# Second layer norm's rows made on ScalarE (scale and bias per row) instead of VectorE

## What was changed

The four VectorE operations per chunk, (x - mean) * rstd, are taken out. VectorE makes one more small tensor, shift = -mean * rstd, for all 32 tiles at once. ScalarE then makes each tile as Identity(rstd * x + shift), with the scale and the bias read per row. It does chunk 0 ahead of its loop, and in step `it` it normalises chunk `it + 1` before it copies chunk `it` out. ScalarE's loop of two steps per turn is written out as eight steps. TensorE, SyncE and GpSimd are not edited; they wait on the same semaphores as before.

```diff
+        shift = sb("shift1", [P, NT])
...
+            nc.vector.scalar_tensor_tensor(shift[:], mean[:], -1.0, rstd[:], ALU.mult, ALU.mult).then_inc(shift_ready, 1)
             for it in range(NC_):
-                for t in range(CH):
-                    n = it * CH + t
-                    last = nc.vector.tensor_scalar(xn[:, n, :], core.x[:, n, :], mean[:, n:n + 1], rstd[:, n:n + 1], ALU.subtract, ALU.mult)
-                last.then_inc(norm_done, 1)
                 if it > 0:
                     low_part(it - 1)
                 if it > 1:
...
         def _(act):
+            act.wait_ge(shift_ready, 1)
+
+            def normalise(it):
+
+                for t in range(CH):
+                    n = it * CH + t
+                    last = nc.scalar.activation(xn[:, n, :], core.x[:, n, :], ACT.Identity, bias=shift[:, n:n + 1], scale=rstd[:, n:n + 1])
+                last.then_inc(norm_done, 1)
+
+            normalise(0)
+
             def step(it, u):
+                if it + 1 < NC_:
+                    normalise(it + 1)
                 act.wait_ge(turned, it + 1)
                 nc.scalar.activation(m.xT[:, bass.ds(it * (CH * P), CH * P)], bT[u][:], ACT.Copy).then_inc(xs_ready, 1)
                 nc.scalar.activation(m.xh[:, bass.ds(it * (CH * P), CH * P)], bT[u][:], ACT.Copy).then_inc(xh_out, 1)
-            steps(act, NC_, step)
+            for it in range(NC_):
+                step(it, it % 2)
```

More of the change, by code:

```diff
@@ L849, in norm1_router @@
         (w_in, wraw_in, w_other, w_scaled, w_high, w_low, pool_own, own, norm_done, turned, xs_ready, xh_out, xl_out, logits_done,
-         logits_out, xn_stored, first_stage) = sems(
+         logits_out, xn_stored, first_stage, shift_ready) = sems(
             nc, ctx, "w1_in wraw_in w_other w_scaled w_high w_low pool_own1 own1 norm_done1 turned1 xs_ready1 xh_out xl_out logits_done1 "
-            "logits_out1 xn_stored first_stage")
+            "logits_out1 xn_stored first_stage shift_ready1")
         parts = ((0, m.wqh, m.wql, -float(D1) ** -0.5), (1, m.wkh, m.wkl, 1.0))
```

## What the kernel has to compute

```python
def _layernorm(x, axis=-1, eps=1e-05):
    m = jnp.mean(x, axis=axis, keepdims=True)
    v = jnp.var(x, axis=axis, keepdims=True)
    return (x - m) / jnp.sqrt(v + eps)
...
x = x + attn0(xn) + ffn0(xn)          # first layer: local attention, top-2 experts
xn = _layernorm(x, axis=-1)           # the norm of this case: 4096 rows of 128
x = x + attn1(xn) + ffn1(xn)          # second layer: causal attention, 16 heads of 64; top-2 of 8 SwiGLU experts
# inside ffn1, the router:
logits = xf @ router_w.T + expert_bias
rw, sel = jax.lax.top_k(logits, 2)
```

## Where the time went without the edit

| what | before |
|---|---|
| median of three runs | 1830.6 us |
| profiled execution: its time, its span | 1829.09 us, 1827.1 us |
| TensorE busy over the span | 1704.0 us (93%) |
| VectorE busy over the span | 1428.4 us (78%) |
| ScalarE busy over the span | 1164.4 us (64%) |
| GpSimd busy over the span | 272.6 us (15%) |
| `norm1_router`: first operation on VectorE to the first of the next stage there | 432.98 to 468.34 us |
| VectorE's normalising (L930), 32 tiles | 13.8 us, mean 521 ns, 325 shortest, 2495 longest |
| ScalarE's copies of one chunk (L947, L948), 128x512 | 597 ns and 591 ns mean |
| granted TensorE clock from 435 to 485 us | 0.50 |

### Its profile

How to read it: one execution, slowest core, us unless ns; L and a number is a source line. 1 busy time by engine, 2 the same in 40 slices (tenths; PEclk the granted TensorE clock), 3 DMA queues, 4 the chain that set the end, 5 groups by cost and what they waited for, 6 DMA issues and landing times. The chain is left out here.

```text
span 1827.1 us, 49057 instructions
## 1 busy us (share of the span) xinstructions
PE 1704.0 (93%) x15940; PEld 1268.5 (69%) x15941; DVE 1428.4 (78%) x3546; ACT 1164.4 (64%) x3365; POOL 272.6 (15%) x506
## 2 busy tenths in 40 slices
PE   5888999996799999999999999999999999989997
PEld 2446777775577777777777777777777777677775
DVE  5888999998688888888887887888888888644445
ACT  1116999995366766766766776776677677533441
POOL 2223222222001001001001001001001001002561
PEclk9998999997699999999999999999999999989999
DMA  2007000002101001001001001001001001031225
GB/s 65 1 0 112 1 0 0 0 0 76 64 24 48 24 23 46 23 23 46 23 23 46 23 23 46 23 23 45 24 23 43 26 23 40 1 99 46 72 67 153
DMA packets 78964, 67.10 MB, mean 37 GB/s; under 512 B 15289, under 2 KB 67138, under 8 KB 78914
## 3 DMA queue, kind: packets, MB, share of 16 engines
q1 hardware_dynamic: 74562, 57.42, 10.7%
q0 software_dynamic: 4352, 9.05, 1.4%
HBM read 22.25 MB, written 18.25 MB: 22 GB/s over the span
## 5 line engine op out<-in xcount | busy, mean ns | idle before, releaser
L1356 DVE TENSOR_REDUCE smin<-psum 128x1 f32<-128x768 f32 (+7 forms) x512 | 368.8, 752 | 112.5 <-PE psum L1180 109.5
L1472 ACT ACTIVATE prob_long<-psum,smin 128x1024 f32<-128x1024 f32 (+3 forms) x256 | 243.9, 954 | 143.4 <-DVE smin L1356 143.2
L1196 PE MATMUL psum<-ident,prob_long 128*128 128x128 f32 x1664 | 236.5, 277 | 9.7 <-ACT probT_short L1481 9.3
L663 ACT ACTIVATE prob<-psum,smin 128x128 f32<-128x128 f32 x512 | 225.1, 755 | 24.3 <-DVE smin L598 23.8
L1196 PEld LDWEIGHTS psum<-ident,prob_long 128*128 128x128 f32 x1664 | 184.7, 141 | 37.8 <-issue 32.2
L1481 ACT ACTIVATE probT_long<-psum 128x512 f32<-128x512 f32 x256 | 152.4, 595 | 87.5 <-PE psum L1196 85.4
L1214 PE MATMUL psum<-probT_long,v 128*64 128x256 f32 (+1 forms) x1792 | 207.8, 371 | 0.0
L663 ACT ACTIVATION_READ_ACCUMULATOR prob<-psum,smin 128x1 f32 x512 | 205.7, 596 | 0.0
L1365 DVE TENSOR_SCALAR prob_long<-prob_long,recip 128x1024 f32<-128x1024 f32 (+3 forms) x256 | 170.9, 668 | 9.1
L1214 PEld LDWEIGHTS psum<-probT_long,v 128*64 128x64 f32 x1792 | 121.6, 136 | 62.2 <-issue 16.3
L1177 PE MATMUL psum<-kh,qh 64*128 64x512 f32 (+3 forms) x768 | 158.6, 403 | 5.4 <-issue 3.0
(11 more groups left out here) (247 smaller groups left out, 3632.9 us busy)
## 6 DMA issues: line engine op xcount, KB each, us to landing
xsb<-xT SPq DMA_DIRECT2D x33, 512.0 KB, 3.1
ws<-wqk SPq DMA_DIRECT2D x33, 256.0 KB, 2.3
rows_of_slots<-zero SPq DMA_DIRECT2D x9, 528.0 KB, 7.9
xg<-rows_of_slots SPq DMA_DIRECT2D x18, 264.0 KB, 2.7
rows<-rows_of_tokens SPq DMA_DIRECT2D x64, 64.0 KB, 1.9
yg<-results_of_tokens SPq DMA_DIRECT2D x16, 256.0 KB, 4.2
rows_of_tokens<-xn SPq DMA_DIRECT2D x8, 256.0 KB, 2.3
out_x<-x SPq DMA_DIRECT2D x8, 256.0 KB, 2.8
```

Of the source, the lines that this page charges most:

```text
L663: last = nc.scalar.activation(prob[:, h, :], bS[g][:, (h % Q4) * P:(h % Q4 + 1) * P], ACT.Exp, bias=smin[:, h:h + 1], scale=-1.0, accum_ou ...
L1196: last = nc.tensor.transpose(bank[:, (k - first) * P:(k - first + 1) * P], prob[j % 2][:, h, k * P:(k + 1) * P], core.ident[:])
L1356: nc.vector.tensor_reduce(smin[:, j, h:h + 1], logit_bank(j, h)[:, 0:n], AX.X, ALU.min).then_inc(smin_ready, 1)
L1472: nc.scalar.activation(prob[j % 2][:, h, 0:n], logit_bank(j, h)[:, 0:n], ACT.Exp, bias=smin[:, j, h:h + 1], scale=-1.0, accum_out=sums[:, ...
```

## Expected

VectorE paced the norm stage, then TensorE would; 5.1 us of stretching and 1.0 us of idling saved, about 0.2 us added, make 5.9 to 6.1 us off 1830.6: 1824.5 us, range 1821.5 to 1828.5.

## Timing with the edit

Run time went up by 2.9%.

The kernel became slower: 1884.27 us (median of 4 runs, 1883.32 to 1886.25) against 1830.04 us before, a ratio of 1.0291 with a 95% interval of 1.0276 to 1.0307. That is 54.2 us more, where about 6 us less was forecast.

What follows compares the result with a forecast made beforehand.

Steps and rivals of the forecast that it cites:

- behind the barrier nothing else changes: Stages after the norm stage's closing barrier: claimed to stay as they were, so only the norm stage's terms enter the sum.
- the gain in the norm stage: Norm stage between two barriers: 5.1 us of VectorE stretching and 1.0 us of TensorE idling go, about 0.2 us added.
- VectorE's other operations keep their length beside GpSimd: Norm stage while GpSimd works on weights: only the normalising stretches, 2.46 and 4.86 us for four tiles against 1.09.
- no more than 0.28 us on ScalarE: Norm stage, ScalarE's load per chunk: four tiles at most 0.28 us each plus about 1.1 us for two copies, 2.2 us.
- TensorE's 2.63 us per chunk: Norm stage: TensorE needs 2.63 us per chunk at a clock of 0.50 and then sets the pace.
- Six intervals: Later norm stage: six chunk intervals of 2.80 us, each shortened by TensorE's 0.17 us of idling, give 1.0 us.
- The rival: Norm stage: ScalarE becomes the chain at 0.7 us a tile, 3.9 us a chunk, about 1833 us; chance of slower 0.07.

## Afterwards

### Why the prediction was wrong

**The main cause.** The forecast was about 6 us off the time; the kernel became 54.2 us slower. The loss lies in the stage after the edited one, where ScalarE's loop of the causal attention was moved by 30 places in ScalarE's instruction stream, and where it then stood, its code was fetched again in every turn. ScalarE stood still for 42.7 + 12.0 = 54.7 us at the head of that loop and three operations behind it, with nothing to wait for in the profile, and the packets that bring its instructions rose from 24 to 94, 5 more for each of 14 turns. With the kernel before left as it was and 30 one-column copies put ahead of that loop, the same 94 packets came and the time was 1886.18 us; with the whole change kept and 20 such copies added, 24 packets were left and the time was 1830.4 us. Beside these two runs the kernel before took 1836.16 us. The Trainium skill (Runtime: NRT & Kernel Launch, Instruction fetch mechanics) says that instructions come in blocks of 16 KiB, that most engines hold two of them, and that a branch to a block not held stalls until it is fetched. The trace agrees in the kind of stall, 3.05 us right behind the branch back; the packets it shows are of 8.2 KB.

**The step that failed: "behind the barrier nothing else changes".** It was put without a reason. It holds for the lines of the later stages, none of which was edited, but not for where their code stands. The diff showed what should have raised the question: ScalarE's rolled loop is replaced by eight written-out steps with 32 more operations, and every later instruction of that engine moves. The attention went from 1093.0 to 1152.2 us, first to last exponential of the short tiles on ScalarE. Together, 59.2 us there, 5.9 us less in the norm stage and 1.2 us of a later start of that stage make 54.5 us, of the 55.9 us between the two profiled spans; nearly all of the rest lies behind the last of these exponentials.

**More than the pauses.** A turn of the loop grew by 73.21 - 68.81 = 4.40 us, its two pauses are 3.05 + 0.72 = 3.77 us. TensorE's windows add up to the whole. In the 12 us from 761 us on it was idle for 3.36 us, 2.84 us more than in the same stretch before (0.52 us). In the last 8 of them its granted clock was 0.84 over 2.97 us of work and then 0.74 over 4.00 us, where it is 1.00 otherwise; reckoned as lost work, an estimate, that is 0.16 x 2.97 + 0.26 x 4.00 = 1.5 us. Both make 4.4 us. A kernel with 16 copies ahead of the loop had one pause of 3.68 us, a clock of 0.59 and 0.56 behind it, and 1908.62 us in all; the same reckoning gives 3.4 + 2.7 = 6.1 us, of the 5.95 us by which its turn of 74.76 us is longer than the one before the change.

**Right: the gain in the norm stage.** The forecast of 5.9 to 6.1 us was borne out at 35.36 - 29.44 = 5.92 us between its borders, and by 5.5 us on the whole kernel once 20 idle copies had moved the loop on. VectorE's normalising had met GpSimd's work on the weights, 4.86 us for four tiles against 1.09; beside the same work TensorE is now busy 3.00 of 3.00 us instead of 0.55. The Trainium skill (SBUF — State Buffer, Who interferes with whom) says that VectorE instructions which use the pair of ports shared with GpSimd get it, or are blocked from it, for whole instructions, and that ScalarE has ports of its own; the trace agrees, as one of VectorE's tiles took up to 2.495 us before the change, and ScalarE's tiles took 478 to 519 ns throughout. The claim that VectorE's other operations keep their length beside GpSimd was too broad: one low part (xT minus its rounded copy) took 0.90 us instead of 0.68 before the change, and one took 2.38 us instead of 0.69 after it. The latter cost little or nothing, as ScalarE's chunks kept coming every 2.49 to 2.50 us.

**Two terms mis-sized, which nearly cancelled.** A tile was put at no more than 0.28 us on ScalarE, from a plain 128x128 copy; with scale and bias per row one took 478 to 519 ns, and one came every 1.54 / 4 = 0.385 us. The Trainium skill (ScalarE: Activation LUTs, What ACT_TABLE_LOAD costs) has 186 ns + 0.833 ns per column for an ACTIVATE, about 93 ns more for each operand per row, and an overlap of about 93 ns back to back, from which an estimate for 128 columns and two such operands is 479 ns for one and 386 ns from one to the next; the trace agrees. So ScalarE is full too, 3.00 of 3.00 us, and a chunk takes it 2.50 us, not 2.2; TensorE does not set the pace alone. TensorE's 2.63 us per chunk, 2.80 less 0.17 of idle time, was too long, because one chunk's work overlaps the next's (it begins the next at 449.28 us and ends this one at 449.40): a chunk comes every 2.50 us. That the sum came out so well is in part luck. Six intervals shorter by 0.13 us than reckoned are worth about 0.8 us more, and the dearer tiles of the last chunk, 1.67 us against 1.10 for four, take about 0.6 us back.

**The rival.** The slower case that was named, ScalarE as the chain of the norm stage at 0.7 us a tile and 1833 us, did not happen: with a tile every 0.385 us a chunk took ScalarE 2.50 us, below the 2.80 us of before. The loss sat in another stage, and no chance was given to a cost of the instructions' places.

**What stays open.** The pauses come and go with the loop's place, and the extra packets with them; that ScalarE waits for these packets is inferred, as no view names what ended the pauses. The loop moved by 6 places showed no loss, by 16 and by 30 the loss, and the changed kernel with its loop moved by 50 in all none; where the edges lie, how many packets the engine keeps, and why 16 places make one longer pause than 30 were not settled. Nor was the size: 30 copies in the kernel before cost 50.0 us, where the changed kernel, with its loop at the same place, lost 54.2 us and the 5.5 us that its norm gains, 59.7 us. The second pause, 12.0 us in all, came only in the changed kernel.

### What to carry to other kernels

A change on one engine moves all later code of that engine, and a long loop behind it can start to be fetched anew in each turn: here 284 instructions, 59.2 us in 14 turns, and a sign flipped from 5.5 us of gain to 54 us of loss. So when a stage that nobody edited gets slower by a fixed amount per turn, look for idle time without a releaser at the loop's head and for the count of instruction packets on the DMA queues, before looking for a reason in the data or the order of work. A few idle instructions ahead of the loop, where the engine waits anyway, tell at once whether its place is the cause, and can be the cure; but try several counts, as here 16 and 30 of them made the loss in a kernel that had none, and 6 did not. A rolled loop is not replaced by written-out steps without reading the stages behind it.

### What the runs showed of the hardware

- The effect of code placement is not a slope, and it comes and goes: in the kernel before, 6 instructions ahead of the loop left 24 instruction packets and 1831.83 us, 16 gave 94 packets and 1908.62 us, 30 gave 94 packets and 1886.18 us; in the changed kernel, whose loop stands as far on as with the 30, another 20 brought back 24 packets and 1830.4 us. The runs with 6 and with 16 are one each.
- A pause of 3 to 4 us on ScalarE can cost more than itself, as TensorE runs dry in it (a turn with one pause of 3.68 us grew by 5.95 us): the granted clock was 0.84 and 0.74 in the next two windows of 4 us after a pause of 3.05 us, and 0.59 and 0.56 after one of 3.68 us.
- ScalarE normalises a 128x128 tile every 0.385 us with scale and bias per row, undisturbed by GpSimd, where VectorE took 0.27 us alone (1.09 / 4) and up to 2.5 us beside it.
